# Context halves all on VectorE, key weights in four pieces, query turns inside heads 1 and 5, key transposes and value rows shifted by a head

## The diff under test

- The low halves of the context's four chunks are all subtracted on VectorE (CL), two of them now inside heads 4 and 5; GpSimd no longer makes any, and their own semaphore goes.
- The first load of Wk (`("K", 0)`, 1 MB) is issued in four pieces of 256 KB with a semaphore each; ScalarE takes the first exponentials ahead of its first two high halves, and the other two ahead of the exponentials of heads 4 and 5.
- In self-attention the transposes of the third key unit stand in head 20 and not 21, the last split of Wv in head 13 and not 16, value rows are copied out one head later, and head 31 gets one more `part`.
- In cross-attention QT of queries 2, 3 and of 6, 7 leaves heads 0 and 4 and stands in heads 1 and 5, behind W; in these heads the score products of the next head come later, behind the third transpose and the first product with the values. The last two splits of the second Wv move within head 1.

```diff
+IN_PIECES = SLOTS + 1
-    order += [("WS", (LOADS.index(("K", 0)), 0)), ("E", 0), ("E", 1), ("WS", (LOADS.index(("K", 0)), 1)), ("E", 2), ("E", 3),
-              ("CL", 0), ("CL", 1), ("VB", 0), ("CL", 2), ("CL", 3), ("S", QUAD), ("T", 0), ("T", 1)]
+    order += [("E", 0), ("E", 1), ("WS", (LOADS.index(("K", 0)), 0)), ("E", 2), ("WS", (LOADS.index(("K", 0)), 1)), ("E", 3),
+              ("CL", 0), ("CL", 1), ("VB", 0), ("S", QUAD), ("T", 0), ("T", 1)]
...
-    transposed, made, halves, attended = {11: 0, 15: 1, 21: 2, 25: 3}, [], [], []
-    values_split = (8, 10, 12, 16)
+    transposed, made, halves, attended = {11: 0, 15: 1, 20: 2, 25: 3}, [], [], []
+    values_split = (8, 10, 12, 13)
     for j in range(QUAD, SA_HEADS):
...
-        if j < 4 * QUAD + 2 or j >= 4 * QUAD and j % 2 == 0:
+        if j < 4 * QUAD + 2 or j % 2 == 0 or j == SA_HEADS - 1:
             u, k = parts.pop(0)
             order.append(("part", (u, k)))
             unit_done = u if k == KT - 1 else None
+        if j in (4, 5):
+            order.append(("WS", (LOADS.index(("K", 0)), j - 2)))
         order.append(("E", j))
         if j in (4, 5):
-            order.append(("WS", (LOADS.index(("K", 0)), j - 2)))
+            order.append(("CL", j - 2))
...
-        order += [("KR", u) for u in before] + [half for half in halves_before if half[0] == "VL"]
+        order += [("KR", u) for u in before] + [half for half in halves_before if half[0] != "KL"]
...
-        if unit_done is not None:
+        if unit_done is not None and UNITS[unit_done][1] == "K":
             order.append(("KV", unit_done))
-            if UNITS[unit_done][1] == "K":
-                made = [unit_done]
-            else:
-                halves.append(("VL", unit_done))
+            made = [unit_done]
+        elif unit_done is not None:
+            halves += [("KV", unit_done), ("VL", unit_done)]
...
-            turned = ("QT", h // 2 + 1) if h % 2 == 0 and h + 2 < KVH else None
+            turned = ("QT", h // 2 + 1) if h == 2 else None
             output = ("W", h - 1) if h > first else None
+            if h == first + 1:
+                steps = [("TT", (h, 0)), ("TT", (h, 1)), output, ("QT", h // 2 + 1), ("TT", (h, 2)), ("OO", (h, 0)), ("XS", (h + 1, 0)),
+                         ("RT", h), ("XE", (h + 1, 0)), ("OO", (h, 1)), ("XS", (h + 1, 1)), ("XR", (h + 1, 0))]
+                steps += [("WS", (SECOND_VALUES, i)) for i in {1: (2, 3)}.get(h, ())]
+                steps += [("XE", (h + 1, 1)), ("OO", (h, 2)), ("XR", (h + 1, 1)), ("OT", h)]
+                if GH <= h < GH + KT - 1:
+                    steps.append(("PB", h - GH + 1))
+                order.extend(steps)
+                continue
...
-                if l == CONTEXT:
-                    eng.wait_ge(c_los, 2)
-                    eng.wait_ge(lo_vector, KT * n + 2)
-                elif n < ON_VECTOR:
+                if n < ON_VECTOR:
                     eng.wait_ge(lo_vector, KT * (n + 1))
...
-                elif what == "CL" and a >= 2:
-                    pool.wait_ge(c_his, a + 1)
-                    nc.gpsimd.tensor_tensor(cT_lo[:, a, :], staged[:, CONTEXT, a, :], f32(cT_hi[:, a, :]), ALU.subtract)\
-                        .then_inc(c_los, 1)
...
-                elif what == "CL" and a < 2:
+                elif what == "CL":
                     split_lo(CONTEXT, a)
...
-                if u == 0 and i < 2:
+                if u == 0:
                     pe.wait_ge(lo_vector, KT * (ON_VECTOR - 1) + i + 1)
-                elif u == 0:
-                    pe.wait_ge(c_los, i - 1)
```

More of the change, by code:

```diff
@@ L158, in attend @@
             steps += [("XE", (h + 1, 0))] * more + summed + [("XS", (h + 1, 1)), ("XR", (h + 1, 0))] * more
-            steps += [("WS", (SECOND_VALUES, i)) for i in {1: (2, 3)}.get(h, ())]
             if h == last:
@@ L338, in build @@
         xt_ps, xt_hi, xt_lo = t.sem("xt_ps"), t.sem("xt_hi"), t.sem("xt_lo")
-        c_los = t.sem("context_los_pool")
         w_his, c_his, lo_vector, lo_pool = t.sem("w_his"), t.sem("c_his"), t.sem("w_los_vector"), t.sem("w_los_pool")
@@ L371, in staged_in @@
         def staged_in(eng, l, i=None):
-            if l < SLOTS:
-                eng.wait_ge(chunk_in[l][i], 16)
+            slot, turn = l % SLOTS, l // SLOTS
+            if l < IN_PIECES:
+                eng.wait_ge(chunk_in[slot][i], 16 * (turn + 1))
             else:
-                eng.wait_ge(slot_in[l % SLOTS], 16 * (l // SLOTS))
+                eng.wait_ge(slot_in[slot], 16 * (turn - (slot < IN_PIECES - SLOTS)))
         def consumed(eng, l):
@@ L476, in _ @@
                     consumed(sp, l - SLOTS)
+                if l >= IN_PIECES:
                     sp.dma_start(staged[:, l % SLOTS], views[what](h)).then_inc(slot_in[l % SLOTS], 16)
@@ L479, in _ @@
                     for i in range(KT):
-                        sp.dma_start(staged[:, l, i, :], views[what](h)[:, i, :]).then_inc(chunk_in[l][i], 16)
+                        sp.dma_start(staged[:, l % SLOTS, i, :], views[what](h)[:, i, :]).then_inc(chunk_in[l % SLOTS][i], 16)
                         if l == 0 and i == 1:
```

## What the kernel has to compute

```python
# x (2,256,512), ctx (2,512,512), all float32
x = layernorm(x + self_attn(x, w_attn, b_attn, w_proj, b_proj))   # 32 heads of 16, causal, ALiBi bias
x = layernorm(x + cross_attn(x, ctx, Wq, Wk, Wv, Wo, q_norm, k_norm))
x = layernorm(x + ffn(x, up, down, perm))                        # per-head 32->128->32, permuted columns

def cross_attn(latents, context, ...):            # 32 query heads of 128 on 8 key/value heads
    kv = concatenate([context, latents], axis=1)  # 512 + 256 keys
    q = rms_norm((latents @ Wq) by head, q_norm)
    k = rms_norm((kv @ Wk) by head, k_norm)
    v = (kv @ Wv) by head
    return softmax(q k^T / sqrt(128)) v @ Wo
```

## Where the time went without the edit

| | us |
|---|---|
| median of 3 runs (all: 257.55, 254.11, 255.14) | 255.14 |
| the profiled execution: its own time | 255.09 |
| its span, slowest core (all cores: 248.9 to 253.2) | 253.2 |
| busy TensorE | 235.1 (93%) |
| busy VectorE | 136.1 (54%) |
| busy ScalarE | 130.1 (51%) |
| busy GpSimd | 89.1 (35%) |

### Profiler output for the unedited kernel

One profiled execution on the slowest core, in us unless ns is written; L12 is line 12 of the kernel. 1 busy time (PEld: TensorE's weight loads), 2 busy tenths in 40 slices (PEclk: granted clock), 3 DMA queues, 4 the chain that ended last, 5 costly groups with the idle time before them and its releaser, 6 DMA issues.

```text
span 253.2 us, 4494 instructions; the slowest of 8 cores (248.9 to 253.2 us)
## 1 busy us (share of the span) xinstructions
PE 235.1 (93%) x1569; PEld 176.5 (70%) x1569; DVE 136.1 (54%) x380; ACT 130.1 (51%) x318; POOL 89.1 (35%) x116
## 2 busy tenths in 40 slices
PE   7899979999888999999979999999999996999991
PEld 7798657786666665658568476788887576777770
DVE  2689945688797436545467173233333564463322
ACT  3599765699685411265577173233434464465220
POOL 5006591755120001268035230303354447533000
PEclk9999986999999999999999999999999999999997
DMA  5999958000500002227590599700000669000000
GB/s 135 298 202 328 284 176 248 5 0 1 168 3 3 0 1 80 88 31 300 171 323 5 129 296 304 269 3 0 0 3 0 125 140 341 20 0 4 0 3 21
DMA packets 17714, 28.55 MB, mean 113 GB/s; under 512 B 3598, under 2 KB 4252, under 8 KB 17692
## 3 DMA queue, kind: packets, MB, share of 16 engines
q1 hardware_dynamic: 17612, 28.19, 38.1%
q10 hardware_dynamic: 80, 0.07, 0.1%
HBM read 28.12 MB, written 0.13 MB: 112 GB/s over the span
## 4 chain that ended last, share of the span: by engine, by line
PE 58%; issue 12%; DVE 8%; POOL 7%; ACT 6%; DMA 5%; SPq 2%; POOLq 0%; ACTq 0%; DVEq 0%
PE bank L223 10%; PE bank L225 9%; PE bank L224 9%; PE bank L1235 5%; PE bank L1279 4%; PE bank L1243 3%; DMA staged<-in_w_attn 3%; PE bank L1212 3%; PE bank L1181 3%; PE bank L1149 3%; ACT s_self L668 2%; DMA perm_cols_i<-in_perm 2%; PE bank L1171 2%; DVE s_self L869 2%; SPq L480 1%
## 5 line engine op out<-in xcount | busy, mean ns | idle before, releaser
L668 ACT ACTIVATE s_self<-s_self,nm_self 128x128 f32<-128x128 f32 x64 | 28.4, 445 | 11.2 <-DVE nm_self L869 10.4
L578 POOL TENSOR_TENSOR k_inv<-k_ms,minus_half 128x4 f32<-128x4 f32 x12 | 12.1, 1011 | 51.8 <-DVE k_ms L905 51.5
L955 DVE TENSOR_REDUCE x_nm<-bank 128x1 f32<-128x768 f32 x16 | 15.3, 954 | 13.7 <-PE bank L1235 13.5
L743 ACT ACTIVATE pT_hi<-bank 128x512 fp32r<-128x512 f32 x24 | 13.6, 597 | 16.1 <-PE bank L1243 15.5
L975 DVE TENSOR_TENSOR pT_lo<-bank,pT_hi 128x512 fp32r<-128x512 f32 x24 | 15.8, 684 | 8.5 <-ACT pT_hi L743 7.7
L869 DVE CUSTOM_DVE_ANT_0 s_self<-bank,distance 128x128 f32<-128x128 f32 x64 | 19.7, 348 | 0.0
L1149 PE MATMUL bank<-ident,s_self 128*128 128x128 f32 x96 | 17.0, 287 | 2.4 <-DVE k_lo L914 1.4
L892 DVE COPY pT_self<-bank 128x384 f32<-128x384 f32 x24 | 13.2, 554 | 10.3 <-PE bank L1149 10.2
L1149 PEld LDWEIGHTS bank<-ident,s_self 128*128 128x128 f32 x96 | 12.3, 148 | 8.3 <-issue 2.4
L734 ACT ACTIVATE prob<-bank,x_nm 128x768 f32<-128x768 f32 x16 | 14.5, 904 | 5.5 <-DVE x_nm L955 5.4
L914 DVE SCALAR_TENSOR_TENSOR k_lo<-bank,norm_weights,k_hi 128x512 fp32r<-128x512 f32 x12 | 9.0, 751 | 14.4 <-ACT k_hi L705 14.3
(11 more groups left out here) (242 smaller groups left out, 642.0 us busy)
## 6 DMA issues: line engine op xcount, KB each, us to landing
staged<-in_Wq SPq DMA_DIRECT2D x8, 1024.0 KB, 8.1
staged<-in_Wo SPq DMA_DIRECT2D x8, 1024.0 KB, 8.6
staged<-in_w_attn SPq DMA_DIRECT2D x12, 256.0 KB, 7.6
staged<-in_Wk SPq DMA_DIRECT2D x2, 1024.0 KB, 10.1
staged<-in_Wv SPq DMA_DIRECT2D x2, 1024.0 KB, 10.7
staged<-in_ctxT SPq DMA_DIRECT2D x4, 256.0 KB, 12.0
staged<-in_w_proj SPq DMA_DIRECT2D x1, 1024.0 KB, 15.0
x_rows<-in_x SPq DMA_DIRECT2D x2, 256.0 KB, 2.9
```

Source lines behind the costliest of these rows:

```text
L668: nc.scalar.activation(s_sb[:, i, b:e], s_sb[:, i, b:e], ACT.Exp, bias=nm[:, c % 2, i, qt:qt + 1], scale=-1.0, accum_out=rsum[:, c % 4, i, ...
L955: nc.vector.tensor_reduce(xnm[:, n % 4:n % 4 + 1], bank[:, 2 * tt:2 * tt + 2, 0:HALF], AX.XY, ALU.min)\
```

## Timing with the edit

Faster: a run takes 2.5% less time than it did.

| | before | after |
|---|---|---|
| median, us (all runs) | 254.64 (254.11 to 257.55, 4 runs) | 248.11 (247.86 to 248.47, 4 runs) |
| ratio of the times, 95% interval | | 0.975 [0.972, 0.978]: faster |
| the profiled execution: its own time | 255.09 | 248.19 |
| its span, slowest core | 253.2 | 246.3 |
| spans of the eight cores | 248.9 to 253.2 | 244.9 to 246.3 |

The account below looks back on a forecast made before the run. TensorE was taken to bound the cross-attention, waiting only for query turns, and chains between engines the start of self-attention. Gains 3.4 + 2.6 + 0.5 = 6.5 us: 255.1 - 6.5 = 248.6 us, range 245.5 to 252.0.

Parts of the forecast that it names:

- The query turns: Cross-attention, heads 0, 1, 4, 5: most of 4.29 us of TensorE idle time goes by moving QT; net 3.4 us.
- the small shifts: Self-attention: shifted key transposes and value rows only move waits among tightly coupled engines; counted as 0.5 us.
- The start of self-attention: TensorE's wait for the third key weight goes and some granted clock comes back; 2.6 us together.
- the wait goes, so 1.6 us: Start of self-attention: with chunks off GpSimd and the weight's high half earlier, TensorE's 1.64 us wait disappears.
- VectorE and ScalarE then limit, so I count 1 us: Behind that wait: full clock could return up to 3 us, but other engines limit and clock may fall elsewhere; 1 us.
- VectorE's two chunks: Start of self-attention: VectorE gets about 1.29 us more work, and had slack while TensorE waited.
- one new wait in head 6: Cross-attention: head 6's later scores lack a query product as cover; reduction and exponential may return as some 0.8 us wait.
- The way to the other side: VectorE's 1.29 us delays heads 4 to 6, clock falls anyway, later scores bring equal waits: 255.5 us, not faster.

## Review

### Why the prediction was right in its time, and where its steps were off

The prediction, 248.6 us, lies beside the measured 248.11 us, and faster by over 2% was forecast. That the sum came so close is luck: its terms missed in opposite directions.

**The main cause of the outcome** is that TensorE's granted clock no longer falls in self-attention on any core of the profiled run. Before, TensorE waited 1.4 to 1.6 us on every core for the third of the four chunks of the first key weight; behind it the clock fell to 0.50 on five of eight cores in the profiled run, and a core on which it did so for the longer stretch needed 50.9 us from the third key product to the output projection and not 47.8 us: 3.1 us. The time is that of the slowest of eight cores, so one such core is enough. With the key weights alone put back as they were (loaded whole, split behind the exponentials) the kernel took 252.7 us and the cores spread again from 245.5 to 250.4 us, with one and the same wait of 1.8 us on the fastest and the slowest. The query turns (2.1 us) and the small shifts in self-attention (1.5 us without any fall) are the rest.

**The start of self-attention**, forecast at 2.6 us (1.6 for the wait, 1 for the clock). The total was near, the shares were not: the wait cost little or nothing, as cores that waited 1.2 to 1.8 us but kept their clock reached the projection at 80.5 to 81.5 us, and those without a wait at 80.0 to 81.4 us; the clock cost 3.1 us. It lay at the lower level for nearly 7 us (0.73, six times 0.50 and 0.85 in slices of 1 us from 35 to 43 us), which takes 3.4 us of full clock, and 3.1 us of these came back: TensorE did limit there. The steps that failed are "the wait goes, so 1.6 us" and "VectorE and ScalarE then limit, so I count 1 us". The profile of before held the answer: its slowest core had a clock of 0.981 and 253.2 us, and core 0 had 0.995 and 248.9 us, with a wait of 1.41 us. The prediction read one core alone. In the time, the whole start put back gave 251.1 us, 3.0 us more than the full change, or 2.1 us when each is set against the kernel before timed beside it (255.53 and 254.64 us).

**What took the wait away.** The prediction named two parts, the context chunks taken from GpSimd and the earlier high half of the weight, and the wait does need both. With the chunks alone back on GpSimd it was 0.5 to 1.7 us again, and TensorE waited for GpSimd; with the key weights alone put back it was 1.2 to 1.8 us, and GpSimd idled for ScalarE's high half. But the time does not follow the wait: with the chunks back it stayed at 248.26 us, with two shorter falls of the clock on eight cores; with the key weights back, and five falls, four of them the longer ones, it was 252.7 us. Why the fall is long in one kernel and short in the other stays open.

**VectorE's two chunks** were to cost nothing, as 1.29 us in its slack. They took 2.7 us together on six of eight cores, on which they ran into GpSimd's own subtractions, and 1.4 us on two, and cores with full clock arrive at the projection at 79.1 to 80.6 us without them and at 80.0 to 81.4 us with them: some 0.5 us. The trace shows a new wait of TensorE, 1.07 us for the inverse row sums at 44 us, on the six cores on which the subtractions were slow; 0.15 to 0.17 us had stood there before. That the slow subtractions make this wait is likely and not shown by a run of its own.

**The small shifts** (key transposes, value rows, last split) were forecast at 0.5 us, as "they only move waits". From the third key product to the projection, cores with full clock need 46.3 us with them and 47.8 us without, where the start is that of before in both: 1.5 us. Of it 0.9 us are the wait of TensorE for the low half of the turned keys, cut from 1.4 to 0.5 us. With them alone undone the kernel took 249.8 us, and in that kernel the clock fell behind this wait on four of eight cores. So the shifts removed a second place at which the clock can fall.

**The query turns** were forecast at 3.4 us and gave 2.1 us (250.24 us with them alone back). 4.29 us of idle time had been read. The forecast of one new wait in head 6 was right in kind (0.41 us measured, 0.8 forecast). Missing were 0.27 us twice, ahead of the scores, and 0.62 and 0.63 us ahead of the last value products: their operand, the low half made by VectorE, was late before as well, but hidden behind the longer wait for the turn. Summed, 0.89 + 1.31 = 2.20 us of waits stand where 4.29 us stood, and 4.29 - 2.20 = 2.09 us.

So on the slowest core of the two traces 6.9 us are 3.07 (clock), 2.08 (turns), 1.68 for the rest of self-attention, and 0.07 elsewhere. The 1.68 us are the shifts' 1.5, less some 0.5 for VectorE's chunks, and 0.7 by which this core lay further back than others already at the third key product before; the start of the cores differs by over 1 us from core to core, so this last part is not owed to the change for certain.

**The way to the other side** (VectorE's two chunks delay the heads, the clock falls anyway: 255.5 us) did not come. Its first half did, at the size above; the clock stayed up.

### What to carry to other kernels

Look at the span and the granted clock of every core before a term is priced: where the cores come apart by clock, the slowest is priced by what the clock costs after a wait, not by the wait, and one core in eight is enough. A wait of TensorE in a stretch that other engines limit can be free in itself and dear in its consequence, so it is worth taking away, all such waits together: with one filled, the clock fell behind the next. A filling must not be longer than the wait; here it took 3.07 us for 1.4 us, and the kernel got no faster. Read who the late engine itself waits for on every core: on one core it was GpSimd's own work, on the seven others ScalarE. And where a wait goes, look at what the next instruction waits for as well: its operand may be late too, and the gain is the difference of the two.

### What the runs showed of the hardware

- Behind one and the same wait the clock falls on some cores and not on others, and not on the same ones from run to run: with the key weights back and waits of 1.83 and 1.84 us it fell to 0.50 on core 5 (0.54 over 36 to 40 us) and stayed at 1.00 on core 0 in one execution. Waits of 1.4 us were enough in self-attention (34 and 65 us); in the cross-attention it fell behind a wait of 1.41 us and a second one of 0.72 us (127 and 129 us, core 1 of the kernel before).
- The cost of a fall behind the wait for the third key weight came in two sizes, 1.5 and 3.1 us, nearly equal in three kernels; behind the later wait for the turned keys it was 1.0 and 2.3 to 2.6 us, and between queries 2 and 3 it was 1.4 us (22.0 against 20.6 us). In short stretches within a fall the clock row reads 0.50, half of full speed: the lower level of 1.2 GHz. The Trainium skill, "TensorE: Matmul & The Clock Gate", Part 1, says that in the kernels measured there the gate's setting was 4 of 8 pulses or 8 of 8, and nothing between; the trace agrees, with 0.50 in every slice of 1 us from 36 to 42 us on core 3 of before, and the mean of 0.69 over 36 to 46 us on that core is a mixture.
- GpSimd needs twice VectorE's time for the same subtraction: 2.56 us against 1.29 us for two chunks of 128x512 in the trace of before. The Trainium skill, "Trainium Architecture — The Big Picture", "The five engines, in one table", calls GpSimd two times slower at streaming elementwise work, and this case's rows agree.
- Where subtractions of VectorE and GpSimd overlap, the one that starts second takes longer. In the profile after, the third and fourth context chunk took VectorE 0.85 to 1.81 us each on six cores, where GpSimd was already subtracting when they started, and 0.69 us each on cores 5 and 7, where it was not; there GpSimd's own subtraction, begun 0.14 us behind VectorE's, took 1.70 us and not 1.29.
